# Swapping the rotary halves by transfers, and scores among the last fronts, in a fused recurrent and attention block

**Profile.** How to read it: one execution, slowest core, us unless ns; L and a number is a source line. 1 busy time by engine, 2 the same in 40 slices (tenths; PEclk the granted TensorE clock), 3 DMA queues, 4 the chain that set the end, 5 groups by cost and what they waited for, 6 DMA issues and landing times.

```text
span 1993.6 us, 31488 instructions; the slowest of 8 cores (1980.9 to 1993.6 us)
## 1 busy us (share of the span) xinstructions
PE 1847.3 (93%) x10112; PEld 832.6 (42%) x10112; DVE 1141.7 (57%) x1713; ACT 942.3 (47%) x1694; POOL 430.0 (22%) x425
## 2 busy tenths in 40 slices
PE   3899999979998899999999898999899999999998
PEld 2244343433444344444444443444344444444443
DVE  6577676656667745666666636766773222232555
ACT  4756556458898532311333235999852121200222
POOL 3232323400003402444444520000530000010000
PEclk9799999988999999999999998999999999999999
DMA  8911111351001043343543261000103212260534
GB/s 216 165 46 62 40 54 48 74 116 22 1 2 33 12 105 70 75 90 66 111 90 81 51 110 25 12 1 1 33 12 54 43 32 43 32 102 8 162 137 159
DMA packets 108766, 129.28 MB, mean 65 GB/s; under 512 B 58848, under 2 KB 76896, under 8 KB 108608
## 3 DMA queue, kind: packets, MB, share of 16 engines
q0 software_dynamic: 31280, 70.53, 20.2%
q1 hardware_dynamic: 76512, 53.60, 9.1%
q10 hardware_dynamic: 816, 3.15, 0.5%
HBM read 155.62 MB, written 29.56 MB: 93 GB/s over the span
## 4 chain that ended last, share of the span: by engine, by line
PE 75%; ACT 7%; issue 6%; DVE 5%; POOL 3%; DMA 2%; SPq 1%; ACTq 0%; DVEq 0%; POOLq 0%
PE ps L2137 29%; PE ps L2331 6%; PE pw L1451 5%; PE ps L2395 4%; PE pw L2331 4%; PE pw L930 4%; PE ps L1494 3%; PE pw L2419 3%; PE pw L906 3%; PE pw L1513 3%; PE pw L1447 2%; PE ps L1499 2%; PE pw L1524 1%; ACT arena L741 1%; ACT arena L1646 1%
## 5 line engine op out<-in xcount | busy, mean ns | idle before, releaser
L2137 PE MATMUL ps<-arena 128*128 128x512 bf16 x2688 | 598.0, 380 | 3.3 <-DMA arena<-w1p 1.9
L2137 PEld LDWEIGHTS ps<-arena 128*128 128x128 bf16 x2688 | 256.6, 97 | 315.1 <-issue 9.2
L2152 ACT ACTIVATE arena<-ps,arena 128x512 bf16<-128x512 f32 x168 | 115.3, 688 | 429.0 <-PE ps L2137 428.9
L2168 DVE SCALAR_TENSOR_TENSOR arena<-ps,arena 128x512 bf16<-128x512 f32 x168 | 125.8, 749 | 313.1 <-ACT arena L2152 313.1
L1646 ACT ACTIVATE arena<-ps,arena 128x512 bf16<-128x512 f32 (+1 forms) x448 | 204.5, 528 | 7.9 <-PE ps L1499 6.1
L2331 PE MATMUL ps<-arena 128*128 128x512 bf16 x672 | 155.3, 385 | 3.2 <-DVE arena L2166 3.2
L2106 POOL DMA_DIRECT2D arena<-w1p x44 | 24.5, 557 | 547.7 <-PE ps L2137 309.5
L1451 PE MATMUL pw<-arena 128*128 128x512 bf16 x512 | 129.4, 398 | 5.9 <-ACT arena L1593 4.0
L930 PE MATMUL pw<-arena 128*128 128x512 bf16 x512 | 124.3, 396 | 10.2 <-DVE arena L650 8.4
L906 PE MATMUL pw<-arena 128*128 128x512 bf16 x512 | 117.5, 383 | 0.6 <-DVE arena L629 0.6
L1756 DVE TENSOR_TENSOR arena<-arena 32x512 bf16<-32x512 bf16 x256 | 106.6, 417 | 5.5 <-DVE arena L1766 0.5
(11 more groups left out here) (190 smaller groups left out, 2825.3 us busy)
## 6 DMA issues: line engine op xcount, KB each, us to landing
arena<-w1p POOLq DMA_DIRECT2D x42, 512.0 KB, 5.4
arena<-w2p POOLq DMA_DIRECT2D x32, 352.0 KB, 6.2
arena<-x POOLq DMA_DIRECT2D x16, 512.0 KB, 4.3
out<-arena SPq DMA_DIRECT2D x16, 512.0 KB, 2.6
arena<-wqkv POOLq DMA_DIRECT2D x16, 384.0 KB, 15.4
arena<-x SPq DMA_DIRECT2D x5, 1024.0 KB, 14.2
kk_d<-arena SPq DMA_DIRECT2D x32, 128.0 KB, 1.8
rq_d<-arena SPq DMA_DIRECT2D x32, 128.0 KB, 1.8
```

The costliest lines, as they stand in the source:

```text
L2137: i = e.e.matmul(m.pb[2 * (n % 2) + a], y.w1[p % 4][:, k * 256 + a * 128:k * 256 + a * 128 + 128], m.xn_at(k, t * 512, 512), start=(k == 0 ...
L2152: e.e.activation(y.ggb[n % 2], m.pb[2 * (n % 2) + 1], AF.Gelu, bias=y.b1v[:, 2 * p + 1:2 * p + 2]).then_inc(s("g_gg"), 1)
L2168: e.e.scalar_tensor_tensor(y.h4[p][:, t * 512:(t + 1) * 512], m.pb[2 * (n % 2)], y.b1v[:, 2 * p:2 * p + 1], y.ggb[n % 2], ALU.add, ALU.mul ...
```

**Old kernel.**

- median of 3 runs: 1990.84 us
- the profiled execution: 1995.11 us
- its span, slowest core: 1993.6 us
- other cores: 1980.9 to 1988.0 us
- TensorE busy: 1847.3 us (93%)
- VectorE busy: 1141.7 us (57%)
- ScalarE busy: 942.3 us (47%)
- GpSimd busy: 430.0 us (22%)
- mean granted TensorE clock, slowest core: 0.973
- products with the sine table, L1756, VectorE: 256 operations, 106.6 us

**Reference program.**

```python
def rotate_half(x):
    x1, x2 = jnp.split(x, 2, axis=-1)
    return jnp.concatenate([-x2, x1], axis=-1)
...
q = l2norm(q) * qs
k = l2norm(k) * ksc
q = q * cos * scale + rotate_half(q) * sin * scale
k = k * cos / scale + rotate_half(k) * sin / scale
...
sim = jnp.einsum('bhwid,bhwjd->bhwij', bq, bk)   # own window and the one before
attn = jax.nn.softmax(sim masked)
out = jnp.einsum('bhwij,bhwjd->bhwid', attn, bv)
x = x + o @ wo
```

**Change tried.** The four 32-partition products per q or k are replaced by four transfers on SyncE's queue, which copy the halves of `qb` or `kb` in exchanged order into `t1`, and one 128-partition product of `t1` in place. The sine table and its scale are laid out for the exchanged order. VectorE's order changes: in the loop the squares of q come first, then the first division, then the rotation. In the opening, k is squared by VectorE instead of ScalarE. The first four score steps of a layer stand among the last fronts and sums of the opening instead of behind them; for that the sums of k's squares in window 0 use the bank of the value products.

```diff
 def square_bank(m, what, w):
-    return m.pb[3 if what == "k" and w == 0 else R_BANK]
+    return m.pb[O_BANK if what == "k" and w == 0 else R_BANK]
...
 pe_attn, opening (act_attn likewise):
         if ic > 0:
             pe_square_sums(e, m, s, l, "k", 0, ic - 1)
+        if ic >= 3:
+            pe_scores(e, m, s, l, 0, 0, 2 * ic - 6)
         if ic < 4:
             pe_front(e, m, s, l, "v", 0, ic)
-    for j in range(4):
-        pe_scores(e, m, s, l, 0, 0, j)
+        if ic >= 3:
+            pe_scores(e, m, s, l, 0, 0, 2 * ic - 5)
...
+def sync_swap(e, m, s, l, what, w, ic):
+    g = 16 * l + 4 * w + ic
+    j = 0 if what == "q" else 1
+    x = (m.lay[l].qb, m.lay[l].kb)[j]
+    if g == 0:
+        for b in range(2):
+            e.wait_ge(s(f"p1_vst{b}"), 16 * 2 * NT)
+    e.wait_ge(s("a_" + what + "b"), g + 1)
+    e.wait_ge(s("a_" + what + "f"), g)
+    for r in range(0, 128, 32):
+        x0 = r + 32 if r % 64 == 0 else r - 32
+        e.e.dma_start(out=m.lay[l].t1[j][r:r + 32, :], in_=x[x0:x0 + 32, :]).then_inc(s("a_sw" + what), 16)
...
 def dve_sin(e, m, s, l, what, w, ic):
-    for r in range(0, 128, 32):
-        x0 = r + 32 if r % 64 == 0 else r - 32
-        i = e.e.tensor_tensor(m.lay[l].t2[r:r + 32, :], x[x0:x0 + 32, :],
-                              m.lay[l].rope[w % 2][x0:x0 + 32, 1024 * j + 512:1024 * j + 1024], ALU.mult)
+    e.wait_ge(s("a_sw" + what), 64 * (g + 1))
+    x = m.lay[l].t1[j]
+    e.e.tensor_tensor(x, x, m.lay[l].rope[w % 2][:, 1024 * j + 512:1024 * j + 1024], ALU.mult).then_inc(s("a_rot"), 1)
...
 dve_attn, opening:
+    for ic in range(5):
+        if ic < 4:
+            dve_square(e, m, s, l, "k", 0, ic)
+        if ic > 0:
+            dve_q_end(e, m, s, l, 0, ic - 1)
+        if ic < 4:
+            dve_cos(e, m, s, l, "q", 0, ic)
+        if ic > 0:
+            dve_k_scale(e, m, s, l, 0, ic - 1)
+        if ic < 4:
+            dve_sin(e, m, s, l, "q", 0, ic)
+            dve_q_sum(e, m, s, l, 0, ic)
+            dve_cos(e, m, s, l, "k", 0, ic)
+            dve_sin(e, m, s, l, "k", 0, ic)
+            dve_k_end(e, m, s, l, 0, ic)
...
 dve_attn, loop:
         if front:
+            dve_square(e, m, s, l, "q", w + 1, ic)
+        dve_div(e, m, s, l, w, ic, 0)
+        if front:
+            dve_square(e, m, s, l, "k", w + 1, ic)
             dve_cos(e, m, s, l, "q", w + 1, ic)
             dve_sin(e, m, s, l, "q", w + 1, ic)
-        dve_div(e, m, s, l, w, ic, 0)
-        if front:
             dve_q_sum(e, m, s, l, w + 1, ic)
-            dve_cos(e, m, s, l, "k", w + 1, ic)
```

More of the change, by code:

```diff
@@ L1466, in pe_square_sums @@
         e.wait_ge(s("p1_g"), 8 * NT)
-        e.wait_ge(s("p1_dv"), NT)
     elif what == "q":
@@ L1487, in pe_scores @@
     e.wait_ge(s("a_kf"), g + 1)
-    if w == 0 and ic == 0:
-        e.wait_ge(s("a_rk"), 2 * (16 * l + 3) + 1)
     kf = m.lay[l].ak[(w if kt >= 4 else w - 1) % 2]
@@ L1506, in pe_values @@
     e.wait_ge(s("a_exp"), score_no(g + 1) - 1 + hh)
+    if w == 0 and ic == 0:
+        e.wait_ge(s("a_rk"), 2 * (16 * l + 3) + 1)
     e.wait_ge(s("a_v"), 4 * (4 * l + w + 1))
@@ L1590, in act_copy_qk, with act_square_q @@
     e.wait_ge(s("a_" + what + "m"), g + 1)
-    e.wait_ge(s("a_t1"), 2 * (g - 1) + (1 if what == "q" else 2))
-    e.wait_ge(s("a_t2"), 2 * (g - 1) + (1 if what == "q" else 2))
+    e.wait_ge(s("a_rot"), max(0, rot_no(g - 1, what, "sin")))
     e.e.activation(m.lay[l].qb if what == "q" else m.lay[l].kb, bank, AF.Copy).then_inc(s("a_" + what + "b"), 1)
-def act_square_qk(e, m, s, l, what, ic):
+def act_square_q(e, m, s, l, ic):
     g = 16 * l + ic
[L1599 to L1602, removed]
+    e.wait_ge(s("a_qm"), g + 1)
+    e.wait_ge(s("a_ss"), 2 * (g - 1) + 1)
+    e.wait_ge(s("a_sq"), 2 * g)
+    e.e.activation(m.lay[l].sq[0], m.pb[F_BANK + F_NO["q", 0, ic] % 2], AF.Square).then_inc(s("a_sq"), 1)
 def act_copy_v(e, m, s, l, w, ts_):
@@ L1666, in act_attn @@
         if ic < 4:
-            act_square_qk(e, m, s, l, "q", ic)
+            act_square_q(e, m, s, l, ic)
             act_copy_qk(e, m, s, l, "q", 0, ic)
@@ L1671, in act_attn @@
         if ic < 4:
-            act_square_qk(e, m, s, l, "k", ic)
             act_copy_qk(e, m, s, l, "k", 0, ic)
@@ L1675, in act_attn @@
             act_norm_k(e, m, s, l, 0, ic - 1)
+        if ic >= 3:
+            act_scores(e, m, s, l, 0, 0, 2 * ic - 6)
         if ic < 4:
             act_copy_v(e, m, s, l, 0, ic)
-    for j in range(4):
-        act_scores(e, m, s, l, 0, 0, j)
+        if ic >= 3:
+            act_scores(e, m, s, l, 0, 0, 2 * ic - 5)
     for i in range(16):
@@ L1730, in dve_rope, with rot_no, sync_attn, dve_square @@
         v.tensor_scalar_mul(t, t, m.lay[l].qks[:, i:i + 1]).then_inc(s("a_tab"), 1)
-def dve_cos(e, m, s, l, what, w, ic):
-    v = e.e
+def rot_no(g, what, step):
+    return 5 * g + (3 if what == "k" else 0) + {"cos": 1, "sin": 2, "sum": 3}[step]
+def sync_swap(e, m, s, l, what, w, ic):
[10 more added lines that the diff above has]
+        e.e.dma_start(out=m.lay[l].t1[j][r:r + 32, :], in_=x[x0:x0 + 32, :]).then_inc(s("a_sw" + what), 16)
+def sync_attn(e, m, s, l):
+    for i in range(16):
+        for what in "qk":
+            sync_swap(e, m, s, l, what, i // 4, i % 4)
+def dve_square(e, m, s, l, what, w, ic):
     g = 16 * l + 4 * w + ic
@@ L1739, in dve_cos @@
     e.wait_ge(s("a_" + what + "b"), g + 1)
[L1740 to L1748, removed]
+    e.wait_ge(s("a_ss"), 2 * (g - 1) + j + 1)
+    if w == 0:
+        e.wait_ge(s("a_sq"), 2 * g + 1)
+    e.e.tensor_tensor(m.lay[l].sq[j], x, x, ALU.mult).then_inc(s("a_sq"), 1)
+def dve_cos(e, m, s, l, what, w, ic):
     g = 16 * l + 4 * w + ic
@@ L1752, in dve_sin @@
     e.wait_ge(s("a_" + what + "b"), g + 1)
-    e.wait_ge(s("a_kf" if j == 0 else "a_t3"), g + j)
-    for r in range(0, 128, 32):
-        x0 = r + 32 if r % 64 == 0 else r - 32
-        i = e.e.tensor_tensor(m.lay[l].t2[r:r + 32, :], x[x0:x0 + 32, :],
-                              m.lay[l].rope[w % 2][x0:x0 + 32, 1024 * j + 512:1024 * j + 1024], ALU.mult)
-    i.then_inc(s("a_t2"), 1)
+    e.wait_ge(s("a_tab"), 4 * (4 * l + w + 1))
+    if what == "q":
+        e.wait_ge(s("a_kf"), g)
+    else:
+        e.wait_ge(s("a_rot"), rot_no(g, "q", "sum"))
+    e.e.tensor_tensor(m.lay[l].t2, x, m.lay[l].rope[w % 2][:, 1024 * j:1024 * j + 512], ALU.mult).then_inc(s("a_rot"), 1)
+def dve_sin(e, m, s, l, what, w, ic):
+    g = 16 * l + 4 * w + ic
+    j = 0 if what == "q" else 1
+    e.wait_ge(s("a_sw" + what), 64 * (g + 1))
+    x = m.lay[l].t1[j]
+    e.e.tensor_tensor(x, x, m.lay[l].rope[w % 2][:, 1024 * j + 512:1024 * j + 1024], ALU.mult).then_inc(s("a_rot"), 1)
 def dve_q_sum(e, m, s, l, w, ic):
     g = 16 * l + 4 * w + ic
[L1763 to L1766, removed]
+    x = m.lay[l].t1[0]
+    e.wait_ge(s("a_rot"), rot_no(g, "q", "sin"))
+    e.e.tensor_tensor(x, x, m.lay[l].t2, ALU.add).then_inc(s("a_rot"), 1)
 def dve_q_end(e, m, s, l, w, ic):
     g = 16 * l + 4 * w + ic
-    e.wait_ge(s("a_t3"), g + 1)
+    e.wait_ge(s("a_rot"), rot_no(g, "q", "sum"))
     e.wait_ge(s("a_rq"), 2 * g + 2)
@@ L1778, in dve_k_end @@
     g = 16 * l + 4 * w + ic
-    e.wait_ge(s("a_t2"), 2 * g + 2)
-    e.wait_ge(s("a_t1"), 2 * g + 2)
+    e.wait_ge(s("a_rot"), rot_no(g, "k", "sin"))
     e.wait_ge(s("a_sm"), score_no(g - 3) if g >= 3 else 0)
@@ L1838, in dve_attn @@
         if front:
+            dve_cos(e, m, s, l, "k", w + 1, ic)
             dve_sin(e, m, s, l, "k", w + 1, ic)
@@ L2526, in sync_program @@
     sync_p1(e, m, s)
+    sync_attn(e, m, s, 0)
     sync_p2(e, m, s)
+    sync_attn(e, m, s, 1)
     sync_p6(e, m, s)
@@ L2578, in host_consts @@
     tables = (cos * scale, sin * scale * sgn[None, :], cos / scale, sin / scale * sgn[None, :])
-    out["rope"] = np.concatenate([np.tile(t.T, (2, 1)) for t in tables], axis=1).astype(np.float32)
+    half = np.r_[32:64, 0:32]
+    out["rope"] = np.concatenate([np.tile(t.T if i % 2 == 0 else t.T[half], (2, 1)) for i, t in enumerate(tables)],
+                                 axis=1).astype(np.float32)
     return out
@@ L2614, in prep_core_inputs @@
     qs, ks = g("L0_ffn_q_scale"), g("L0_ffn_k_scale")
-    m["qks"] = np.ascontiguousarray(np.stack([np.tile(t, (1, 2)) for t in (qs, qs, ks, ks)],
+    half = np.r_[32:64, 0:32]
+    m["qks"] = np.ascontiguousarray(np.stack([np.tile(t, (1, 2)) for t in (qs, qs[:, half], ks, ks[:, half])],
                                              axis=2)).astype(np.float32)
```

**Estimate beforehand.** The prediction took TensorE to bound the loop, with ScalarE close behind. Its terms, 4 + 7 + 2 - 2 = 11 us off 1990.8, gave 1980 us, between 1970 and 1991.

**Effect.** Run time went up by 0.94%.

The changed kernel takes 2008.9 us (2006.61 to 2009.11, 4 runs) against 1990.18 us for the kernel before on the same chip (1986.84 to 1991.89, 4 runs): a ratio of 1.0094, 95% interval 1.0076 to 1.0111. It is 19 us slower where 11 us less were forecast.

What follows compares the result with a forecast made beforehand.

Steps and rivals of the forecast that it cites:

- VectorE's shorter work in the loop: Loop: one full-width product for four half-width saves 1.3 us a set, mostly on an engine with spare time; almost no gain.
- The charge of 2 us for the transfers: 256 small transfers between VectorE's steps, each landing in about 2 us, mostly covered between copies; 2 us lost.
- nine or so us between two copies: Time between two copies, said to cover the chain's growth of 2.5 us less the 1.3 us saved.
- The exception for table and weight loads: Copy intervals cover the longer swap chain except where table or weight loads hold the DMA engines; within the 2 us charge.
- 7 us from the first four score steps put among the last fronts: End of both openings: scores among the last fronts hide TensorE's gaps, about 4 us in the first stage; 7 us for both.
- 4 us from the divisions moved ahead of the rotation: Value products waited 7.3 us for the division in four places; earlier divisions save 4 us over both stages.
- 2 us from a granted clock that stays up longer: Less idle before the loop may keep the granted clock, 0.86 in one first-stage stretch, up a little longer; 2 us gained.
- The way to the other side: Swaps of 5 us or more stall VectorE; TensorE waits 1 us in 24 loop steps: 2004 us; 0.10 for slower.

**Why the prediction was wrong.**

The forecast was 11 us faster; the kernel became 19 us slower, by a ratio of 1.0094. The main cause is that the eight small transfers per pair of heads are issued one after another by SyncE, about 0.6 us each, inside the cycle that sets the pace of each layer's opening (the twelve pieces of q, k and v that are made ahead of the loop). A second part of the loss goes with transfers that land some 6 us after their issue, and not 1.9, beside table and weight loads. With half as many transfers for the same bytes the kernel took 1994.2 us, a ratio of 1.0005, and with the opening's exchange done by VectorE itself 1996.9 us, a ratio of 1.0021.

- **VectorE's shorter work in the loop was given almost nothing: right.** VectorE was busy for 11 to 13 us per 25 us and not for about 17, and from the second step on the loops took 191.9 and 193.7 us against 191.7 and 193.9 before. On the slowest core VectorE waited up to 2.6 us for transfers in those steps, and it cost nothing: from 525 to 625 us TensorE was busy for 24.1 to 24.6 of every 25 us and ScalarE for 22.5 to 22.9.

- **The charge of 2 us for the transfers: this is the step that failed.** A swap is the exchange of the halves of q or of k. The forecast took one transfer's 2 us landing for its time, and put it against "nine or so us between two copies". Both halves were off. The swap is four issues of 0.51 to 0.58 us of one queue, with short gaps, and the last lands 1.86 us after its own issue: 3.7 us from the first issue (436.01 to 439.65 us in the trace of after). The set of k queues behind that of q, and makes it 6.2 us for the pair. And nine us was the wrong slack. In the first opening before, the last two copies of q followed each other after 6.3 us (433.31 and 439.65 us in its trace). The three fronts between them, of eight matmuls each, take 1.89 us each, since the matmuls overlap; eight durations of 0.38 us added up three times would give nine. After the change these copies of q came 8.7 us apart (440.26 and 448.97 us). With VectorE's multiplication of q by its norm moved ahead of the squares of k, the products of k still came every 8.3 us. The openings went from 22.4 and 23.4 us to 31.1 and 27.2, the first steps behind them from 4.7 us to 7.0 and 7.8: +17.9 us where 2 were charged. Some 9 of them lie in the second and third interval between copies of q, two in each opening. With VectorE's own copies in place of the transfers of the openings, these took 23.3 and 23.2 us. The Trainium skill, "DMA: Bandwidth & Descriptors", section "Anatomy of one DMA", gives a DMA issued from GpSimd a fixed part of about 2.0 us, whatever its size. The 1.9 us of the 32 KB and the 2.0 us of the 64 KB transfers here, issued from SyncE, are of that size. The Trainium skill, on the same page, section "Rules for kernel authors", advises one transfer over two to disjoint halves of the partitions, because the two share the same DMA engines. The runs bear out the direction, here from four transfers to two and with the issues as the reason that is seen: with 128 transfers in place of 256 the openings were 6.1 and 3.6 us shorter.

- **The exception for table and weight loads was named, but given no time of its own.** In the first layer five of the eight transfers of the first pair of heads landed some 6 us after their issue, beside a load of 1024 KB and one of 512 KB, and the first two copies of q were 9.0 us apart for 5.4: 3.6 of the 17.9 us. In the first step of the second layer, beside a table load of 512 KB, a transfer landed 5.8 us after its issue, VectorE waited 4.2 us for it, and TensorE then 3.0 us for a division behind that wait. That the loads are the reason is read from the traces and was not tested by moving a load.

- **7 us from the first four score steps put among the last fronts: wrong in size.** That change alone, on the kernel before, took 1991.6 us, a ratio of 0.9993 (0.9968 to 1.0018), and shortened the stretch from the last k copy to the end of the first step by only 0.8 and 0.6 us. The gaps were also smaller than reckoned: of the 7.4 us between the last sums of k's squares and the loop's first front TensorE was busy for 4.5 and not 3.4, at a granted clock of 0.83, so they came to 3.0 us and not 4, and for the second stage 3 us were taken where the row showed a wait of 2.00. The idle 2.00 us for the k norm became 1.69 us for an exponential. ScalarE is busy 11.3 us of the stretch of 14.9 us that follows the last k copy, and its work was only put in another order. A gap of one engine was counted as gain without asking what the engine that ends it was doing. How much of what stayed is due to ScalarE's order and how much to the low clock there, no run separates.

- **4 us from the divisions moved ahead of the rotation: wrong.** The idle time of TensorE before the products with v that the division ended rose from 7.3 to 14.8 us, and the loops did not shorten. With two transfers for four it was 5.6 us, and the kernel was still no faster than before.

- **2 us from a granted clock that stays up longer: wrong.** In the stretch behind both openings the clock was 0.78 before and 0.76 after, and behind the first 0.77 with the scores alone. The wait in front of the loop's first front stayed, and that front ran at half speed, before and with the scores alone (3.62 us for 1.89). In the first opening the clock even fell, from 1.00 to 0.89, where TensorE now waits up to 3.5 us at a time for a copy that waits for the transfers.

- **The way to the other side was named, but not its main place.** The counter-case put 5 us swaps into 24 steps of the loop, with VectorE stalled in its order, a division behind it and TensorE waiting 1 us each time. Something like it happened in the first step of each layer, which grew by 2.3 and 3.1 us. The later steps absorbed the swaps; the opening, where a copy of q was due every 6.3 us, did not, and lost 8.7 and 3.8 us. The chain of waits of the kernel before had the four products with the sine table as 25% of the first opening, so they stood on the path there, and a latency in their place had to be paid for.

**What to carry to other kernels.**

When small transfers replace work of an engine, price the set and not one of them: number of issues times the issue time of their queue, plus one landing, and two sets on one queue add up. Put that against the period of the tightest stage in which it stands, measured from one repeat of the same instruction to the next, and look at the stages that start the pipeline apart from the steady loop. Ask too which bulk loads are under way when a small transfer is issued. And an idle gap is a gain only as far as the engine that ends it has idle time of its own in that stretch.

**What the runs showed that was not expected.**

- Beside a weight load of 1024 KB and a table load of 512 KB, the last transfer of the first pair of heads in layer 0 landed 6.0 to 6.8 us after its issue on the eight cores; the same transfer in layer 1, with no load beside it, took 1.8 to 1.9 us.
- SyncE's issue of a 32 KB transfer between two places of the arena took 0.51 to 0.58 us as a rule, and a 64 KB one as long (0.57 us median, against 0.575). Doubling the size of the transfers did not change the landing either (2.0 against 1.9 us).
- Four 32-partition copies of 512 bf16 on VectorE took 0.284 us each, where products of the same shape took 0.416 us. With the full-width product behind them, the exchange still costs nearly what the four products did.
- VectorE lost 74 us of busy time in all (1141.7 to 1068.0) and no stage of the table got shorter by more than 1.3 us, of which 0.8 and 0.6 us came with the scores alone.
